# A two-layer GATv2 and gated-FFN kernel: the edge pass shares one Block with the stage behind it, and VectorE takes over part of the weighing of its last nine tiles

## The chip, the cores and the metric

The kernel runs on one core of a Trainium2 chip. The metric is the device time of one execution in microseconds (us), the median of the runs shown.

## The reference

Inputs: node features `x` (20000 x 512, f32) and 10000 edges `src`, `dst`, sorted by `dst`. The steps:

```python
h = layernorm(x)
for l in (0, 1):                         # GATv2, 4 heads of 128 columns
    xl, xr = h @ Wl + bl, h @ Wr + br
    logit = sum_c(att * leaky_relu(xl[src] + xr[dst], 0.2))   # edges and one self loop per node
    alpha = softmax of logit over the edges with the same dst
    h = segment_sum(xl[src] * alpha, dst) + bias
    if l == 0: h = elu(h)
x = x + h
n = layernorm(x)
g = mean over rows of relu(n @ gfc1_w.T + gfc1_b) @ gfc2_w.T + gfc2_b    # 8 gates
W1, b1, W2, b2, ln_g, ln_b: each merged from a base and 8 task vectors
y = relu(n @ W1.T + b1) @ W2.T + b2      # 32 hidden units
out = x + layernorm(n + y) * ln_g + ln_b
```

A node without an incoming edge has its own row `xl` as its result, since its self loop has the whole weight; only nodes that edges point to need softmax and sum.

## The kernel before, in words

Seven stages follow one another, each a function with a Block of its own, in which every engine has its own program: `transform_first` (layer norm and `xl` of layer 0 for 157 tiles of 128 nodes, stored to `rows0`), `edge_pass(0)`, `transform_second` (ELU and `xl` of layer 1, stored to `rows1`), `edge_pass(1)`, `gate` (residual, layer norm, the gate's large matmul), `merge` and `ffn`. Nothing orders the work but the program text of each engine and the waits on semaphores. At a Block's end all engines meet at a barrier. `group` (L91) makes a stage's semaphores and leaves a callback that, when the stage's context closes, runs `clear` (L83): one more Block, in which POOL clears the semaphores one by one while the rest wait. Matmuls are split in high and low parts (three per product), so both transforms keep PE busy.

**The edge pass** (L563 on) works through T = 79 tiles of 128 edges. POOL gathers each tile's rows from `rows` into `ring` (L686, L688); PE transposes the own rows and multiplies them with `wr` (L924, L932, root bias L935); DVE adds, applies the leaky ReLU and reduces to logits (L790 to L807). Tiles form groups of nine (eight groups), then four (tiles 72 to 75) and three (76 to 78). At a group's last tile DVE finds the maxima by scans (`peaks`, L815 to L825), ACT takes exponentials (`exps`, L737) and DVE turns them into shares (`sums_up`, L837 to L842).

Then each tile is weighed and summed: ACT's `weigh` (L741) scales the source rows into `w1` and the own rows into `w2`, four activations each (L744, L746); for each pair of tiles POOL's `add_own` (L690) adds `w2` to `w1` by an accumulating DMA (L696); DVE's `accumulate` adds it to the running sum `acc` (L853, or four instructions L859 at a group's first tile); SP's `store` writes `acc` to `touched` (L666). `weigh` of tile t waits until tile t - WR is accumulated, since `w1` and `w2` are rings of WR = 6 tiles. The step numbers `weigh_at`, `added_at` and `sum_at` place this in each engine's loop; tiles 69 to 78 are accumulated after the loop (`late`). ACT's loop runs, for each step, the copy of the transposed tile (L729), the weighing that is due, and `exps`.

**The end of the edge pass** joins segments that run over the borders of the 128 partitions (each partition holds 79 consecutive edges): DVE picks each partition's first result (L877 to L882), SP sends the partition ends round through DRAM (L671, L674), and DVE, ACT and PE form the weights (L887 to L901, L757, L760, L940) with which PE adds the partition ends up (L945). When every row is stored, POOL fetches the rows to be joined (L713), DVE scales and adds (L908, L913), and POOL scatters the joined rows to `touched` (L717) and waits until they have landed.

**The stage behind it**: in `transform_second` SP loads tiles of `rows` into `vin` (L997, eleven tiles ahead), POOL's `fetch` replaces the rows of touched nodes by those in `touched` (L960, an indirect DMA, one per tile), DVE and ACT form the ELU (L1048, L1026, L1054), PE transposes (L1078) and multiplies (L1093 to L1095), SP stores (L1002). Its multiplication is five tiles behind the first step. `gate` has the same shape with two loads per tile (`g_vin` L1144, `g_xin` L1145), the fetch, and DVE's residual (L1226) at its head, and PE's large matmul (L1285 to L1287). `build` calls the stages; `edge_pass` opens `nc.Block` after making its buffers, as do the others.

Of the kernel before, what the change touches and what calls it, by code (L numbers as in the profile page):

```python
# [5 lines left out]
F32 = mybir.dt.float32  # L6
F32R = mybir.dt.float32r
# [9 lines left out]
H = 4  # L17
# [13 lines left out]
CATCH = 30  # L31
LEAD = 7
# [67 lines left out]
def build(nc, x, xT, xT_rest, src, dst, w, out):  # L100
# [19 lines left out]
    with ctx:  # L120
# [15 lines left out]
        with ExitStack() as gnn:  # L136
            def sb(name, shape, dt=F32):
                return gnn.enter_context(nc.sbuf_tensor(name, shape, dt))

            g["wr"] = sb("wr", [P, KC, D])  # L140
            g["att"] = [sb(f"v_att{l}", [P, D]) for l in range(2)]
            g["shift"] = [sb(f"v_shift{l}", [P, D]) for l in range(2)]
            g["bias_ones"] = sb("bias_ones", [33, P], F32R)
            g["src_row"], g["dst_row"] = sb("src_row", [P, T], I32), sb("dst_row", [P, T], I32)
            for k in ("same", "gap", "start_gap", "first_end"):
                g[k] = sb(k, [P, T])
            g["same_w"], g["gap_w"] = sb("same_w", [P, H * W]), sb("gap_w", [P, H * W + 1])
            g["joins"] = sb("joins", [P, P])
            g["no_join"] = sb("no_join", [P, 1])
            g["join_row"] = sb("join_row", [P, 1], I32)  # L150
            transform_first(nc, g)
            edge_pass(nc, 0, g)
            transform_second(nc, g)
            edge_pass(nc, 1, g)
        with ExitStack() as c:
# [408 lines left out]
def edge_pass(nc, layer, g):  # L564
# [52 lines left out]

    def due(k, at):
        return [t for t in range(T) if at[t] == k]

    with ExitStack() as c:
        def sb(name, shape, dt=F32):
# [22 lines left out]
        s = group(nc, c, f"e{layer}", "w_loaded w_high w_low b_loaded chain ready transposed featT root z leaky product product_own logit "  # L645
                  "bottom exps shares weighted summed trail_set trail_stored others_loaded "
                  "share_exps share_sums share_in share_T share_copied shared joined cleared",
                  stored=AR)
# [4 lines left out]
        block = c.enter_context(nc.Block(no_gpsimd_drain=True))  # L653
# [3 lines left out]
        def _(sp):  # L657
# [19 lines left out]
            sp.wait_ge(s["others_loaded"], 16)  # L677
            for u in range(AR):
# [898 lines left out]
```

## Time and profile before

| what | value |
|---|---|
| runs | 2972.57, 2971.72, 2969.34 us; median 2971.72 |
| profiled execution | 2969.64 us, span 2967.5 us, mean granted clock 0.944 |
| PE / DVE / ACT / POOL busy | 88% / 84% / 50% / 42% of the span |
| `edge_pass(0)` | from about 539 to 1019 us |
| `transform_second` | 1022 to 1554 us |
| `edge_pass(1)` | 1556 to 2036 us |
| `gate` | 2039 to 2592 us |
| PE idle ahead of L940 | 45.96 us, in either layer |

The times of the stages are read from the trace: each ends where its last transfer has landed or POOL begins to clear. The share of busy time is an average over stages that different engines limit; what a change at a seam is worth is read from the seam. All times below count from the start of the profiled execution's span.

### The profile page before, as it was taken

Reading aid. Unit: us, or ns where it says so; the run is one execution under the profiler, and the core shown is the slowest. Engines: PE = TensorE matmul, PEld = TensorE weight load, DVE = VectorE, ACT = ScalarE, POOL = GpSimd, SP = SyncE. Lnnn points to the kernel's source line nnn. Section 1 sums busy time; section 2 is a strip of 40 time slices with the busy share of each in tenths; the row PEclk is TensorE's granted clock in tenths of the full one; section 3 lists DMA queues with packets and bytes.
Section 4 is the critical chain, followed back from the end, with each engine's and each line's share of the span. In section 5 each row is a group of like instructions: output and inputs, shape, how many; then the busy total and the mean of one; then the engine's idle time right before and its main releaser. Section 6 shows DMA issues by size and latency. Waiting matters only on the chain. (4 is left out here: it accounts for less than half of the span.)

```text
span 2967.5 us, 39771 instructions
## 1 busy us (share of the span) xinstructions
PE 2612.9 (88%) x11179; PEld 1789.4 (60%) x11179; DVE 2487.9 (84%) x5383; ACT 1491.6 (50%) x3621; POOL 1242.0 (42%) x1132
## 2 busy tenths in 40 slices
PE   6999999799887099999998989852999999979997
PEld 5777777443333078888874434321788888746665
DVE  7999998699999467777757999985988888369998
ACT  3545555155555333333321655653788778525554
POOL 0012220578885233333317888842333333014444
PEclk8999999899999599999999999975999999989999
DMA  8989999679897578888856889867999999469999
GB/s 324 341 308 321 318 319 347 205 212 253 244 250 202 181 261 275 270 269 264 264 203 196 242 247 253 248 175 252 375 359 349 346 349 348 128 185 250 248 252 174
DMA packets 320436, 787.00 MB, mean 265 GB/s; under 512 B 53744, under 2 KB 54288, under 8 KB 310010
## 3 DMA queue, kind: packets, MB, share of 16 engines
q1 hardware_dynamic: 220152, 539.68, 51.9%
q0 software_dynamic: 97616, 241.01, 33.2%
q10 hardware_dynamic: 2452, 3.79, 0.4%
q8 instruction: 92, 1.51, 0.2%
q14 instruction: 124, 1.02, 0.1%
HBM read 468.08 MB, written 328.75 MB: 269 GB/s over the span
## 5 line engine op out<-in xcount | busy, mean ns | idle before, releaser
L932 PE MATMUL bank<-wr,nT_e 128*128 128x512 f32 x1264 | 594.0, 614 | 69.3 <-DVE z_e L790 58.5
L1093 PE MATMUL bank<-whi,t_hi 128*128 128x512 f32 x1256 | 523.8, 417 | 23.5 <-DVE t_lo L409 23.5
L1094 PE MATMUL bank<-wlo,t_hi 128*128 128x512 f32 x1256 | 498.4, 397 | 0.0
L1095 PE MATMUL bank<-whi,t_lo 128*128 128x512 f32 x1256 | 497.3, 396 | 0.0
L932 PEld LDWEIGHTS bank<-wr,nT_e 128*128 128x128 f32 x1264 | 234.9, 196 | 325.3 <-issue 270.6
L960 POOL DMA_INDIRECT vin<-touched,node_slot x157 | 171.1, 1090 | 331.8 <-DMA vin<-rows 313.0
L960 POOL DMA_INDIRECT g_vin<-touched,node_slot x157 | 175.2, 1116 | 322.0 <-DMA g_xin<-in_x 299.6
L1093 PEld LDWEIGHTS bank<-whi,t_hi 128*128 128x128 f32 x1256 | 237.8, 189 | 72.2 <-issue 16.7
L686 POOL DMA_INDIRECT ring_e<-rows,dst_row x158 | 209.6, 1327 | 165.3 <-POOLq L84 130.3
L1095 PEld LDWEIGHTS bank<-whi,t_lo 128*128 128x128 f32 x1256 | 237.8, 189 | 57.6
L1094 PEld LDWEIGHTS bank<-wlo,t_hi 128*128 128x128 f32 x1256 | 238.7, 190 | 44.3
L1285 PE MATMUL bank<-g_hi,whi 128*128 128x512 f32 (+1 forms) x640 | 263.0, 411 | 0.0
L1452 POOL DMA_DIRECT2D out<-f_y x157 | 135.6, 864 | 293.5 <-DVE f_y L1488 290.6
L1032 ACT CAST t_hi<-bank 128x512 fp32r<-128x512 f32 (+1 forms) x157 | 91.5, 583 | 329.4 <-PE bank L1095 329.3
L1287 PE MATMUL bank<-g_lo,whi 128*128 128x512 f32 (+1 forms) x640 | 251.8, 394 | 0.0
L1286 PE MATMUL bank<-g_hi,wlo 128*128 128x512 f32 (+1 forms) x640 | 251.1, 392 | 0.0
L744 ACT ACTIVATE w_e<-ring_e,lg_e 128x128 f32<-128x128 f32 x632 | 201.4, 391 | 93.2 <-DVE lg_e L842 46.9
L701 POOL TENSOR_TENSOR z_e<-z_e,v_att 128x512 f32<-128x512 f32 x158 | 203.0, 1285 | 99.0 <-DVE z_e L796 98.3
L1061 DVE TENSOR_TENSOR t_lo<-bank,t_hi 128x512 fp32r<-128x512 f32 (+1 forms) x157 | 108.1, 688 | 153.4 <-PE bank L1095 153.4
L729 ACT COPY nT_e<-bank 128x512 f32<-128x512 f32 x158 | 91.6, 580 | 269.7 <-PE bank L924 269.7
L299 POOL DMA_INDIRECT ordered<-pair,place x79 | 76.8, 972 | 353.6 <-DVE place L461 353.6
L790 DVE TENSOR_TENSOR z_e<-bank,ring_e 128x1024 f32<-128x1024 f32 x158 | 192.1, 1216 | 20.2 <-PE bank L935 14.0
(242 smaller groups left out, 5874.3 us busy)
## 6 DMA issues: line engine op xcount, KB each, us to landing
rows<-t_row SPq DMA_DIRECT2D x312, 512.0 KB, 3.8
touched<-acc_e SPq DMA_DIRECT2D x158, 256.0 KB, 4.5
xin<-in_x SPq DMA_DIRECT2D x156, 256.0 KB, 4.7
xTin<-in_xT SPq DMA_DIRECT2D x156, 256.0 KB, 3.6
w_e<-w_e POOLq DMA_DIRECT2D x78, 512.0 KB, 4.9
vin<-rows SPq DMA_DIRECT2D x156, 256.0 KB, 4.0
g_vin<-rows SPq DMA_DIRECT2D x156, 256.0 KB, 5.8
g_xin<-in_x SPq DMA_DIRECT2D x156, 256.0 KB, 6.4
```

The costliest lines, as they stand in the source:

```text
L686: pool.indirect_dma_start(ring[:, u, 0:2, :].rearrange("p a d -> p (a d)"), None, whole, bass.IndirectOffsetOnAxis(g["dst_row"][:, t:t + 1 ...
L701: pool.tensor_tensor(z[:, b, 0, :], z[:, b, 0, :], att[:, :], ALU.mult).then_inc(s["product_own"], 1)
L744: act.activation(w1[:, b, h * C:(h + 1) * C], ring[:, u, 2, h * C:(h + 1) * C], ACT.Copy, scale=share_of(lg, SRC, t, h))
L790: dve.tensor_tensor(z[:, b, :, :], psR[t % 2][:, :].unsqueeze(1).to_broadcast([P, 2, D]), ring[:, u, 1:3, :], ALU.add).then_inc(s["z"], 1)
L932: pe.matmul(psR[b][:, :], nT[:, b, cc, :], wr[:, cc, :], start=(cc == 0), stop=False)
L960: pool.indirect_dma_start(to, None, g["touched"][layer][:, :], bass.IndirectOffsetOnAxis(g["node_slot"][0:r, t:t + 1].bitcast(U32), 0), bo ...
L1093: pe.matmul(ps, hi[:, cc, :], whi[:, cc, :], start=(cc == 0), stop=False)
L1094: pe.matmul(ps, hi[:, cc, :], wlo[:, cc, :], start=False, stop=False)
L1095: last = pe.matmul(ps, lo[:, cc, :], whi[:, cc, :], start=False, stop=(cc == KC - 1))
L1285: pe.matmul(psG[cc][:, 0:n], whi[:, k, cols], hi[:, b, k, 0:n], start=(k == 0), stop=False)
L1286: pe.matmul(psG[cc][:, 0:n], wlo[:, k, cols], hi[:, b, k, 0:n], start=False, stop=False)
L1287: last = pe.matmul(psG[cc][:, 0:n], whi[:, k, cols], lo[:, b, k, 0:n], start=False, stop=(k == KC - 1))
```

## The change

`edge_pass`, `transform_second` and `gate` now receive their semaphores and the Block from `build`. `edge_pass(0)` and `transform_second` write into one Block, `edge_pass(1)` and `gate` into another, so each engine runs on from the one stage's program into the other's with no barrier and no clearing between; the semaphores of both stages are cleared behind the shared Block. SP no longer waits at the edge pass's end for its stores. `add_bias1` and `g_unit_bias` are allocated first, so `vin`, `g_vin` and `g_xin` lie in memory that the edge pass's `ring` has left, and SP loads into them behind its last stores.

In the edge pass, tiles 71, 73, 75 and 77 (`helped`) are weighed by DVE with two instructions (`weigh_too`) instead of eight activations on ACT; POOL's `add_own` then waits for both engines. In ACT's loop `exps` stands ahead of the weighing of the same step.

```diff
+TAIL = 9
...
         transform_first(nc, g)
+        with ExitStack() as c:
+            signals, second = edge_signals(nc, c, 0), second_signals(nc, c)
+            block = c.enter_context(nc.Block(no_gpsimd_drain=True))
+            edge_pass(nc, 0, g, signals, block)
+            transform_second(nc, g, second, block)
+        both = ExitStack()
+        signals, gating = edge_signals(nc, both, 1), gate_signals(nc, both)
+        block = both.enter_context(nc.Block(no_gpsimd_drain=True))
+        edge_pass(nc, 1, g, signals, block)
+        gnn.close()
...
-                gate(nc, g, inputs)
+                gate(nc, g, inputs, gating, block)
+                both.close()
                 merge(nc, g, inputs)
...
+    helped = [t for t in range(T - TAIL, T) if t % 2]
+
+    def helped_to(t):
+        return len([q for q in helped if q <= t])
...
                 store(t)
-            sp.wait_ge(s["others_loaded"], 16)
-            for u in range(AR):
-                sp.wait_ge(s["stored"][u], 16 * len(range(u, T, AR)))
...
-                pool.wait_ge(s["weighted"], t + 1)
+                pool.wait_ge(s["weighted"], t + 1 - helped_to(t))
+                need(pool, s["weighted_too"], helped_to(t))
...
-                for t in due(k, weigh_at):
-                    weigh(t)
                 if 0 <= k < T:
                     exps(k)
+                for t in due(k, weigh_at):
+                    if t not in helped:
+                        weigh(t)
...
+            def weigh_too(t):
+                i, u, b = group_of[t], t % R, t % WR
+                shares = columns2(lg, i)[:, :, :, t - first[i] + 1].unsqueeze(3).to_broadcast([P, 2, H, C])
+                dve.wait_ge(s["shares"], i + 1)
+                need(dve, s["summed"], t - WR + 1)
+                dve.tensor_tensor(heads(w1[:, b, :]), heads(ring[:, u, 2, :]), shares[:, SRC, :, :], ALU.mult)
+                dve.tensor_tensor(heads(w2[:, b, :]), heads(ring[:, u, 1, :]), shares[:, OWN, :, :], ALU.mult).then_inc(s["weighted_too"], 1)
...
-            for t in late[:-3]:
-                accumulate(t)
+            for k in range(T, steps):
+                for t in due(k - 1, weigh_at):
+                    if t in helped:
+                        weigh_too(t)
+                for t in due(k, sum_at):
+                    if t in late[:-3]:
+                        accumulate(t)
```

**POOL at the seam of layer 0.** Before, from the last pair's `add_own` over the row fetch, the scatter, the clearing (L88) and the next stage's first fetch:

```order
L696 DMA w_e<-w_e 128x1024 [waits e0_weighted] x5
L696 DMA w_e<-w_e 128x512 [waits e0_weighted]
L713 DMA w_e<-touched,join_row 128x512 [waits e0_stored3,e0_stored2,e0_stored4,e0_stored1,e0_stored5,e0_stored0,e0_cleared]
L717 DMA touched<-w_e,join_row 10112x512 [waits e0_joined]
L621 UNCONDITIONAL_BRANCH [waits join_stored]
L85 UNCONDITIONAL_BRANCH [waits barrier_Pool_Activation_PE_DVE_SP_gather]
L88 ISA x36
L84 UNCONDITIONAL_BRANCH
L1008 UNCONDITIONAL_BRANCH [waits barrier_Pool_Activation_PE_DVE_SP_gather]
L960 DMA vin<-touched,node_slot 128x512 [waits t1_loaded0]
```

And now, in the changed kernel's own line numbers:

```order
L712 DMA w_e<-w_e 128x1024 [waits e0_weighted]
L712 DMA w_e<-w_e 128x1024 [waits e0_weighted_too,e0_weighted] x4
L712 DMA w_e<-w_e 128x512 [waits e0_weighted_too,e0_weighted]
L729 DMA w_e<-touched,join_row 128x512 [waits e0_stored3,e0_stored2,e0_stored4,e0_stored1,e0_stored5,e0_stored0,e0_cleared]
L733 DMA touched<-w_e,join_row 10112x512 [waits e0_joined]
L1044 UNCONDITIONAL_BRANCH [waits join_stored]
L993 DMA vin<-touched,node_slot 128x512 [waits t1_loaded0]
```

The two barriers and the clearing between the scatter and the first fetch are gone from this place; the wait for the scatter (`join_stored`) is still there.

**SP at the same seam**, from the last nine stores of the edge pass on. Before:

```order
L674 DMA z_e<-trails 128x1024 [waits e0_trail_stored]
L666 DMA touched<-acc_e 128x512 [waits e0_summed] x9
L621 UNCONDITIONAL_BRANCH [waits e0_stored3,e0_stored2,e0_stored4,e0_stored1,e0_stored5,e0_stored0,e0_others_loaded]
L992 UNCONDITIONAL_BRANCH [waits barrier_Pool_Activation_PE_DVE_SP_release]
L997 DMA vin<-rows 128x512 x12
L1002 DMA rows<-t_row 128x1024 [waits t1_left]
```

And now:

```order
L692 DMA z_e<-trails 128x1024 [waits e0_trail_stored]
L684 DMA touched<-acc_e 128x512 [waits e0_summed] x9
L1028 UNCONDITIONAL_BRANCH
L1033 DMA vin<-rows 128x512 x12
L1038 DMA rows<-t_row 128x1024 [waits t1_left]
```

The twelve loads of the next stage stand right behind the last store, with no wait between.

**DVE in the tail of the edge pass**, after the picked results are reduced (`picked_e`). Before, six of the late accumulations follow one another:

```order
L882 TENSOR_REDUCE picked_e<-nT_e 128x8 [waits e0_chain]
L853 SCALAR_TENSOR_TENSOR acc_e<-acc_e,same,w_e 128x512 [waits e0_stored3,e0_summed,w_added1,e0_chain]
L853 SCALAR_TENSOR_TENSOR acc_e<-acc_e,same,w_e 128x512 [waits e0_summed,e0_stored4,w_added2]
L853 SCALAR_TENSOR_TENSOR acc_e<-acc_e,same,w_e 128x512 [waits e0_summed,e0_stored5,w_added2]
L859 SCALAR_TENSOR_TENSOR acc_e<-acc_e,lg_e,w_e 128x128 [waits e0_summed,e0_stored0,w_added0]
```

Now `weigh_too` (L867, L868) of tiles 73 and 75 stands among them:

```order
L910 TENSOR_REDUCE picked_e<-nT_e 128x8 [waits e0_chain]
L867 TENSOR_TENSOR w_e<-ring_e,lg_e 128x512 [waits e0_summed,e0_shares,e0_chain]
L868 TENSOR_TENSOR w_e<-ring_e,lg_e 128x512
L878 SCALAR_TENSOR_TENSOR acc_e<-acc_e,same,w_e 128x512 [waits e0_summed,e0_stored3,w_added1]
L878 SCALAR_TENSOR_TENSOR acc_e<-acc_e,same,w_e 128x512 [waits e0_summed,e0_stored4,w_added2]
L867 TENSOR_TENSOR w_e<-ring_e,lg_e 128x512 [waits e0_summed,e0_shares]
L868 TENSOR_TENSOR w_e<-ring_e,lg_e 128x512
L878 SCALAR_TENSOR_TENSOR acc_e<-acc_e,same,w_e 128x512 [waits e0_summed,e0_stored5,w_added2]
```

Tile 73's pair stands ahead of the accumulations of tiles 69 and 70, tile 75's ahead of that of tile 71. Tile 71's pair stands earlier, ahead of the last group's `sums_up` and two accumulations, and tile 77's behind that of tile 72.

## Rows read from the trace of the kernel before

**Rows 1.** Stretches: us; PE, PEld, DVE, ACT, POOL busy (x); PEclk, DMA share, GB/s.

```profile
957.00:1043.28 86.28, 7.24 (x28) 5.40 (x29) 44.36 (x117) 33.59 (x105) 21.46 (x21) 0.52 0.62 181
1043.28:1551.00 507.72, 507.53 (x2498) 415.07 (x2496) 350.53 (x617) 170.20 (x306) 160.34 (x148) 1.00 0.79 261
1974.00:2083.27 109.27, 17.88 (x56) 10.70 (x57) 70.78 (x186) 50.53 (x138) 29.23 (x28) 0.52 0.73 234
2083.27:2588.00 504.73, 504.73 (x2493) 413.93 (x2491) 416.05 (x1021) 387.03 (x904) 156.60 (x140) 1.00 0.94 327
```

**Rows 2.** Timeline of ACT, layer 0's tail: start, us, instruction, idle before and releaser.

```profile
968.39 1.28 ACT L744 ACTIVATE w_e<-ring_e,lg_e 128x128 f32<-128x128 f32 x4 [2.94 <-DVE acc_e L859]
...
980.08 0.21 ACT L737 ACTIVATE lg_e<-lg_e 128x32 f32<-128x32 f32 x1
```

**Rows 3.** Timeline of DVE, the same tail.

```profile
975.74 0.75 DVE L853 SCALAR_TENSOR_TENSOR acc_e<-acc_e,same,w_e 128x512 f32<-128x512 f32 x1 [1.76 <-DMA w_e<-w_e]
980.33 0.17 DVE L837 TENSOR_TENSOR lg_e<-lg_e,total_e 128x4 f32<-128x4 f32 x1 [3.83 <-ACT lg_e L737]
...
985.38 2.52 DVE L853 SCALAR_TENSOR_TENSOR acc_e<-acc_e,same,w_e 128x512 f32<-128x512 f32 x3
...
996.37 1.64 DVE L853 SCALAR_TENSOR_TENSOR acc_e<-acc_e,same,w_e 128x512 f32<-128x512 f32 x2 [6.31 <-DMA w_e<-w_e]
...
1000.13 0.69 DVE L892 TENSOR_TENSOR z_e<-z_e,best_e 128x512 f32<-128x512 f32 x1
...
1005.91 1.64 DVE L853 SCALAR_TENSOR_TENSOR acc_e<-acc_e,same,w_e 128x512 f32<-128x512 f32 x2
```

**Rows 4.** Timeline of POOL, SP, DVE and PE over the first seam.

```profile
971.13 0.88 POOL L696 DMA_DIRECT2D w_e<-w_e  x1 [4.43 <-ACT w_e L746]
...
988.96 0.86 POOL L696 DMA_DIRECT2D w_e<-w_e  x1 [7.64 <-ACT w_e L746]
...
1022.03 6.91 SPq L997 DMA_DIRECT2D vin<-rows  x12
...
1027.64 1.02 POOL L960 DMA_INDIRECT vin<-touched,node_slot  x1 [10.05 <-DMA vin<-rows]
...
1040.83 0.43 DVE L1048 TENSOR_SCALAR mn<-vin 128x512 f32<-128x512 f32 x1 [1.08 <-DMA vin<-touched,node_slot]
...
1043.28 0.78 PE L1093 MATMUL bank<-whi,t_hi 128*128 128x512 f32 x1
```

**Rows 5.** Lines L621 and L88 (one clearing): count, ns min/median/max, first and last start.

```profile
L621 POOLq COMPARE_BRANCH  x2: 41/42/44, 1019.2 to 2036.2; - x2
...
L88 POOLq EVENT_SEMAPHORE_RANGE_CLEAR  x36: 37/38/43, 1019.5 to 1021.8; - x36
```

**Rows 6.** DMA issues from 955 to 1045: count, KB each, median us to landing.

```profile
wr<-in_Wr ACTq DMA_DIRECT2D x1, 1024.0 KB, 12.8
...
vin<-touched,node_slot POOLq DMA_INDIRECT x11, 5.7
...
w_e<-touched,join_row POOLq DMA_INDIRECT x1, 3.2
```

**Rows 7.** DMA issues, from 1045 to 1500 (first) and from 1974 to 2090.

```profile
vin<-touched,node_slot POOLq DMA_INDIRECT x140, 3.4
...
g_vin<-touched,node_slot POOLq DMA_INDIRECT x19, 6.4
```

**Rows 8.** Timeline over the second seam: the head of the gate.

```profile
2044.12 1.02 POOL L960 DMA_INDIRECT g_vin<-touched,node_slot  x1 [9.46 <-DMA g_xin<-in_x]
...
2045.45 1.02 POOL L960 DMA_INDIRECT g_vin<-touched,node_slot  x1 [0.31 <-issue]
...
2051.06 0.69 DVE L1226 TENSOR_TENSOR g_x<-g_xin,g_vin 128x512 f32<-128x512 f32 x1 [0.90 <-DMA g_vin<-touched,node_slot]
```

**Rows 9.** Timeline of ACT and PE at the end of a group of nine in layer 0.

```profile
837.69 0.27 ACT L737 ACTIVATE lg_e<-lg_e 128x80 f32<-128x80 f32 x1 [4.65 <-DVE lg_e L825]
837.87 0.57 ACT L729 COPY nT_e<-bank 128x512 f32<-128x512 f32 x1
...
841.86 2.05 PE L932 MATMUL bank<-wr,nT_e 128*128 128x512 f32 x2 [2.47 <-DVE z_e L790]
```

More of the change, by code:

```diff
@@ L135, in build @@
         g["banks"] = [ctx.enter_context(nc.psum_tensor(f"bank{i}", [P, D], F32)) for i in range(8)]
[L136 to L154, printed above, removed]
+        gnn = ExitStack()
@@ new lines, in sb @@
+        def sb(name, shape, dt=F32):
+            return gnn.enter_context(nc.sbuf_tensor(name, shape, dt))
+        g["wr"] = sb("wr", [P, KC, D])
+        g["att"] = [sb(f"v_att{l}", [P, D]) for l in range(2)]
+        g["shift"] = [sb(f"v_shift{l}", [P, D]) for l in range(2)]
+        g["bias_ones"] = sb("bias_ones", [33, P], F32R)
+        g["src_row"], g["dst_row"] = sb("src_row", [P, T], I32), sb("dst_row", [P, T], I32)
+        for k in ("same", "gap", "start_gap", "first_end"):
+            g[k] = sb(k, [P, T])
@@ L561, in _, with edge_signals, edge_pass @@
             pipeline(n_tiles, [(digits_across, 6), (look_up, 4), (multiply, 2), (histogram, 0), (offset_sums, 0), (tails_across, 0)])
-def edge_pass(nc, layer, g):
+def edge_signals(nc, c, layer):
+    return group(nc, c, f"e{layer}", "w_loaded w_high w_low b_loaded chain ready transposed featT root z leaky product product_own logit "
+              "bottom exps shares weighted weighted_too summed trail_set trail_stored others_loaded "
+              "share_exps share_sums share_in share_T share_copied shared joined cleared",
+              stored=AR)
+def edge_pass(nc, layer, g, s, block):
     T, w = g["T"], g["w"]
@@ L643, in edge_pass @@
         picked = nT[:, :, :, :].rearrange("p b c n -> p (b c n)")[:, 0:2 * H * T].rearrange("p (a h t) -> p a h t", a=2, h=H)
[L645 to L648, printed above, removed]
         got, got0 = g["gathered"], list(g["gathered_before"])
@@ L962, in fetch_over, with second_signals, transform_second @@
                             bounds_check=P * g["T"] - 1, oob_is_err=False).then_inc(sem, 16)
-def transform_second(nc, g):
+def second_signals(nc, c):
+    return group(nc, c, "t1", "vectors_loaded shifted wr_loaded negative exps features transposed high low multiplied left",
+              loaded=VR, stored=VR)
+def transform_second(nc, g, s, block):
     N, w = g["N"], g["w"]
@@ L978, in sb @@
             return c.enter_context(nc.sbuf_tensor(name, shape, dt))
+        add_bias = sb("add_bias1", [P, D])
         vin = sb("vin", [P, VR, D])
@@ L1096, in multiply_split, with gate_signals, gate @@
     return last
-def gate(nc, g, inputs):
+def gate_signals(nc, c):
+    return group(nc, c, "g", "b_loaded x1 stats aggregated scale inverted offset normed transposed high low multiplied units "
+              "summed weights_set norms_loaded norm_merged norms shifted", loaded=GX, stored=OR, stored_T=2)
+def gate(nc, g, inputs, s, block):
     N, w, x = g["N"], g["w"], g["x"]
@@ L1136, in gate @@
             g["gathered_before"][t % GX] += 16
-        block = c.enter_context(nc.Block(no_gpsimd_drain=True))
         @block.sync
```

17 lines of the change are left out of this document (9 added, 8 removed).

## Prediction

> **What bounds the kernel now.** I read the busy time by stretch first. Behind either seam PE limits: it is busy for 507.53 of 507.72 us in `transform_second` and for 504.73 of 504.73 in `gate`, at clock 1.00 [rows 1]. A stage that starts earlier therefore ends earlier by as much. In the seams PE hardly works: 7.24 of 86.28 us before the first matmul of `transform_second`, 17.88 of 109.27 before that of `gate`, at a mean clock of 0.52, and no engine is busy for over two thirds of it [rows 1]. A seam is a chain of waits, and what the change is worth is what it takes out of that chain. The sum is made against the profiled execution, 2969.64 us, which lies 2.08 under the median of 2971.72.
>
> The timelines of ACT, DVE and POOL give the chain of layer 0; layer 1 repeats it 1017 us later. ACT weighs tiles 69 to 73 one behind the other, from 968.39 to 980.08, and only then takes the exponentials of the last group [rows 2]: 11.69/5 = 2.34 us a tile. DVE waits 3.83 us for them, begins the shares at 980.33, and reaches the late accumulations at 985.38 [rows 3]. Tiles 74 and 75 hang on an accumulating DMA that POOL starts at 988.96, when ACT has weighed tile 75 [rows 4]; DVE waits 6.31 us for it and ends them at 996.37 + 1.64 = 998.01 [rows 3]. Then come the weights of the joins and tiles 76 to 78, which end at 1005.91 + 1.64 = 1007.55. The row fetch, the scaling and the scatter follow; the scatter has landed when POOL branches at 1019.2 [rows 5]. Barrier, 36 clears and barrier bring SP's first load at 1022.03, POOL's first fetch waits for it until 1027.64, and the first matmul starts at 1043.28 [rows 4, 5].
>
> **The change, part by part.**
>
> *(a) The tail.* With tiles 71 and 73 off ACT, the last exponentials come at 968.39 + 2 x 2.34 = 973.1. They are no longer what DVE waits for: the accumulation of tile 68 stands ahead of the shares on DVE and waits for an add that was issued at 971.13 and landed at 975.74, so it ends at 976.49 [rows 3, 4]. The shares then begin 980.33 - 976.5 = 3.8 us earlier, and the picking (5.05 us as before) ends at 981.5. One instruction of `weigh_too` is priced at 0.69, as a product of 128x512 on DVE [rows 3]; its other end is 1.17, half of ACT's 2.34. DVE then does tile 73 (1.4, to 982.9), accumulates 69 and 70 (0.82 each, to 984.5) and does tile 75 (to 985.9). Tile 74 is long done on ACT, so POOL's add for this pair starts at 986.2 and lands 4.6 us later (as the one of 971.13 did) to 7.4 us later (988.96 to 996.37): 990.8 to 993.6. The pair 72 and 73, tile 77 and their sums keep DVE to 991.1, so tiles 74 and 75 end at 992.7 to 995.2 instead of 998.01, a gain of 5.3 to 2.8. I take 3.9, near the middle and the size of the step in the shares. With 1.17 for each of the four instructions ahead of that add, 1.9 of the lower gain is lost: ends -5.3 and -0.9. The 9.54 us from there to 1007.55 stay: ACT's tiles 76 and 78 and DVE's 77 are done within the chain of the joins.
>
> *(b) Loads beside the joins.* From the last accumulation to the landed scatter takes 1019.2 - 1007.55 = 11.65 us. Now the next stage's twelve loads and `wr` run beside the last store, the row fetch and the scatter. Gathers landed in 5.7 us in the crowded seam and in 3.4 in the steady stage, 6.4 in the gate's head [rows 6, 7]: +2.3 and +3.0 for a transfer. For three in a chain that is 6.9 and 9.0; zero is the other end. I take half, +3.5 and +4.5, since the last store and the row fetch go out while the loads only begin.
>
> The Trainium skill, "DMA: Bandwidth & Descriptors", section "Issuing engines are not separate DMA queues", says that transfers started by ScalarE, SyncE or GpSimd run on the same 16 DMA engines and interleave; this speaks against pulling loads forward into a chain of small transfers. Taken to its end it is rival 2, at the time given there. The same page, section "Queues, rings and completion order", says that an engine takes turns between queues packet by packet; by that term (b) would be near zero, as in rival 4. The trace of before does not show loads and join together.
>
> *(c) Barrier, clears, first load.* POOL goes from the landed scatter straight to the first fetch, whose load landed long before. Layer 0: 1027.64 - 1019.2 = 8.4, less 0.2 to issue, gives -8.2. Layer 1: 2044.12 - 2036.2 = 7.9, so -7.7 [rows 4, 5, 8].
>
> *(d) The lead-in.* From the first fetch to the first matmul took 15.64 us, since fetches waited for loads. The last one needed was the fifth, whose tile DVE takes at 1040.83, 2.45 before that matmul [rows 4]. With the loads there, fetches follow every 1.3 us (2044.12 to 2045.45) [rows 8]: 4 x 1.3 + 4.0 to land + 2.45 = 11.65, so -4.0; with 5.7 and 3.4 to land, -2.3 and -4.6. In the gate the first fetch to DVE's residual took 6.94 us [rows 8]; at 4.0 it is -2.9, at 6.4 and 3.4 -0.5 and -3.5. Its next 32 us, from there to the first matmul at 2083.27, are paced by DVE tile by tile and stay.
>
> *(e) Clears moved.* They are not saved. The edge pass's clearing now stands behind `transform_second` and behind `gate`, where nothing covers it: 2.3 us between first and last of 36 [rows 5] and a barrier, 2.5, at most the 2.83 from 1019.2 to 1022.03. Twice: +5.0.
>
> *(f) Exponentials ahead of the weighing.* At five group ends in each layer a weighing of 2.34 moves from the time in which ACT waits 4.65 us for DVE to behind the exponentials, ahead of the next copy [rows 9]. The copy then ends at 837.69 + 0.27 + 2.34 + 0.57 = 840.9, and PE's next root product starts at 841.86, held by DVE: 1.0 us of cover, cost nothing.
>
> **Sum.** Layer 0: -3.9 + 3.5 - 8.2 - 4.0 = -12.6. Layer 1: -3.9 + 4.5 - 7.7 - 2.9 = -10.0. With +5.0: **-17.6**, so 2952.0, and against the median **2954.1 us**. With all ends favourable: -18.1 - 16.5 + 5.0 = -29.6 (2942.1); with all against: -4.5 - 0.1 + 5.7 = +1.1 (2972.8).
>
> **The rivals.**
>
> *1. The copies come late (slower).* If a copy of (f) is later than its 1.0 us of cover, the edge pass, which then has no slack between PE and DVE, loses up to the whole weighing at each group end: 10 x 2.34 = 23.4, net +5.8, **2977.5**. It decides from a copy that ends more than 1.0 us behind 840.9. For it: ACT runs its queue strictly in order. Against: the same pitch at all ten ends. Chance 4%.
>
> *2. The join waits for the loads.* The loads pulled forward lie ahead of the row fetch, and it lands only with them. The first load before went out at 1022.03 and `wr`, issued by ACT within 1 us of it, landed after 12.8 [rows 4, 6]: 13.7 us for the batch. Starting at 1003.7 it is done at 1017.4, while the row fetch (3.2 us alone [rows 6], 2.9 behind the last sum) would land at 1009.8: (b) is 7.6; in the gate, with half as many loads again, about 10. Then 4.1 and 5.5 are lost: -8.0, **2963.7**. For it: the DMA share in the gate is 0.94 [rows 1]. Against: different queues, few rows. Chance 14%.
>
> *3. The tail does not shorten.* DVE's products, or adds that still take 7.4 us beside stores, use up what ACT gives back: -17.6 + 7.8 = -9.8, **2961.9**. For it: DVE is the engine that accumulates, and now weighs as well. Chance 15%.
>
> *4. No contention.* (b) is zero: -25.6, **2946.1**. For it: the row fetch is small and has a queue of its own. Chance 15%.
>
> *5. The seam does not close.* The first fetch stays behind a wait as long as the old one, and only the moved clears are left: no gain, 2972 to 2977. The order of POOL's instructions speaks against it. Chance 2%.
>
> The forecast has 50%.
>
> **How the numbers follow.** Forecast and rivals 2 to 4 hold 94% and all lie more than 0.2% (5.9 us, about what a measurement of this kernel can tell from no change) under the median, but rivals 2 and 3 by only 2 to 4 us more, and they may come together; of their 29 I count 8 as no difference, with half of rival 5. Faster 0.86, same 0.09, slower 0.05. The range of 2943 to 2966 takes in rivals 2 to 4 and leaves out 1, 5 and the outer ends.
>
> **What would show it.** In the changed profile: no clears between edge pass and next stage, and two clearings behind `transform_second` and `gate`; the last group's exponentials near 973; tile 78 accumulated near 1003.7; the scatter landed near 1019; the first fetch within 1 us of it; the first matmul near 1030.7; `gate`'s first near 22.6 us less the 2.5 of a clearing, so 20.1 us earlier than 2083.27; steady stretches of 507 and 505 us as before. The prediction is wrong if the row fetch or scatter takes over 8 us, if PE's root products wait for L729's copies, or if the products of `weigh_too` take over 1.2 us each.

## The result: 0.2% faster, a third of what was forecast

The changed kernel took 2966.43 us (median of 20 runs, 2962.99 to 2971.22) against 2972.53 for the kernel before: ratio 0.998, interval [0.9974, 0.9986]. That is 6.1 us less where 17.6 were forecast, and 0.4 us outside the range. The profiled execution took 2965.63 us, its span 2963.6 (before 2967.5).

The timelines of ACT, DVE and PE in the profile of the changed kernel, the tail of layer 0 first. A tail is counted from the end of PE's last root product, which is the first line before the change and the second now, to the end of tile 78's sum:

```profile
956.35 0.50 PE L935 MATMUL bank<-root_bias_e,bias_ones 33*128 33x512 f32 x1
```
```profile
958.48 0.50 PE L968 MATMUL bank<-root_bias_e,bias_ones 33*128 33x512 f32 x1
```

```profile
975.22 0.21 ACT L753 ACTIVATE lg_e<-lg_e 128x32 f32<-128x32 f32 x1
```
```profile
975.14 0.68 DVE L867 TENSOR_TENSOR w_e<-ring_e,lg_e 128x512 f32<-128x512 f32 x1
...
977.88 0.75 DVE L878 SCALAR_TENSOR_TENSOR acc_e<-acc_e,same,w_e 128x512 f32<-128x512 f32 x1 [0.79 <-DMA w_e<-w_e]
978.55 0.16 DVE L854 TENSOR_TENSOR lg_e<-lg_e,total_e 128x4 f32<-128x4 f32 x1
...
993.03 1.14 DVE L884 SCALAR_TENSOR_TENSOR acc_e<-acc_e,lg_e,w_e 128x128 f32<-128x128 f32 x4 [4.73 <-DMA w_e<-w_e]
...
996.77 1.63 DVE L878 SCALAR_TENSOR_TENSOR acc_e<-acc_e,same,w_e 128x512 f32<-128x512 f32 x2 [0.74 <-DMA w_e<-w_e]
...
1006.31 1.64 DVE L878 SCALAR_TENSOR_TENSOR acc_e<-acc_e,same,w_e 128x512 f32<-128x512 f32 x2
...
1021.80 0.87 DVE L941 TENSOR_SCALAR w_e<-w_e,gain_e 128x128 f32<-128x128 f32 x4 [13.19 <-DMA w_e<-touched,join_row]
```
```profile
1039.43 0.78 PE L1129 MATMUL bank<-whi,t_hi 128*128 128x512 f32 x1
```

POOL's timeline of the same stretch, with the adds of the pairs (72, 73) and (74, 75), the row fetch, the scatter and the first fetch:

```profile
985.43 0.86 POOL L712 DMA_DIRECT2D w_e<-w_e  x1 [7.58 <-DVE w_e L868]
988.17 0.86 POOL L712 DMA_DIRECT2D w_e<-w_e  x1 [1.88 <-DVE w_e L868]
...
1015.69 1.12 POOL L729 DMA_INDIRECT w_e<-touched,join_row  x1 [17.82 <-DMA touched<-acc_e]
1024.66 1.06 POOL L733 DMA_INDIRECT touched<-w_e,join_row  x1 [7.85 <-DVE w_e L946]
1028.23 1.03 POOL L993 DMA_INDIRECT vin<-touched,node_slot  x1 [2.50 <-DMA touched<-w_e,join_row]
```

The DMA issues from 1004 to 1030 (count, KB each, median us to landing):

```profile
vin<-rows SPq DMA_DIRECT2D x12, 256.0 KB, 7.4
wr<-in_Wr ACTq DMA_DIRECT2D x1, 1024.0 KB, 8.4
touched<-acc_e SPq DMA_DIRECT2D x3, 256.0 KB, 7.1
...
w_e<-touched,join_row POOLq DMA_INDIRECT x1, 6.1
touched<-w_e,join_row POOLq DMA_INDIRECT x1, 2.6
```

ACT's load of `wr`, which stands ahead of those three stores, and POOL's row fetch, scatter and first fetch in seam 2, where tile 78's sum ended at 2020.91:

```profile
1005.23 0.46 ACTq L1057 DMA_DIRECT2D wr<-in_Wr  x1
```
```profile
2023.84 1.11 POOL L729 DMA_INDIRECT w_e<-touched,join_row  x1 [13.10 <-DMA touched<-acc_e]
2033.46 1.06 POOL L733 DMA_INDIRECT touched<-w_e,join_row  x1 [8.51 <-DVE w_e L946]
2039.11 1.02 POOL L993 DMA_INDIRECT g_vin<-touched,node_slot  x1 [4.59 <-DMA touched<-w_e,join_row]
```

Up to the shares the steps came as forecast: 978.55, which answers to 980.33 in [rows 3], in an edge pass that stood 2.1 us later in this profile. The adds of the last pairs then landed after 993.03 - 985.43 = 7.6 and 996.77 - 988.17 = 8.6 us. Behind tile 78's sum (1007.95) the row fetch was issued 7.7 us later instead of 2.9, and DVE had its row after 6.1 us instead of 3.2. The first fetch stood 0.9 us behind the landed scatter, with its loads there. Read in the same way from the two profiles, us from step to step:

| step | seam 1 before, after | seam 2 before, after |
|---|---|---|
| PE's last root product to tile 78's sum (tail) | 50.70, 48.97 | 50.69, 48.28 |
| to the row fetch's issue | 2.91, 7.74 | 2.87, 2.93 |
| to DVE scaling the row | 3.21, 6.11 | 3.33, 6.76 |
| to the scatter's issue | 2.86, 2.86 | 2.85, 2.86 |
| to the first fetch | 11.11, 3.57 | 10.52, 5.65 |
| to DVE's first tile | 6.85, 3.40 | 6.94, 3.37 |
| to the first matmul | 8.79, 7.80 | 32.21, 32.11 |
| sum | 86.43, 80.45 | 109.41, 101.96 |

Three terms lie outside the seams. From the last matmul of `transform_second` to SP's next instruction 5.88 became 8.42, from the gate's last to the next matmul 5.85 became 8.71: the moved clearings, +5.4. The gate's matmul stretch grew from 507.83 to 509.85. The last root product of layer 0 came at 958.98 instead of 956.85, mostly from the unchanged first stage; over the profiles of all kernels run here it lies between 956.2 and 959.0, so this says nothing of the change. Without it, the two seams, the clearings and the gate give -6.0 - 7.4 + 5.4 + 2.0 = -6.0, near the 6.1 by which the medians differ.

### The profile page after: what moved, and what is told of

It reads as the page before. It is cut to its first block and busy times, and to the rows that moved or that the text cites. A ratio compares the mean times of both kernels' runs of the same rounds, so it can differ in the third digit from the quotient of the medians.

```text
span 2963.6 us, 39697 instructions
## 1 busy us (share of the span) xinstructions
PE 2617.9 (88%) x11179; PEld 1791.7 (60%) x11179; DVE 2496.6 (84%) x5399; ACT 1472.7 (50%) x3557; POOL 1243.8 (42%) x1132
## 5 line engine op out<-in xcount | busy, mean ns | idle before, releaser
L965 PE MATMUL bank<-wr,nT_e 128*128 128x512 f32 x1264 | 594.2, 614 | 69.5 <-DVE z_e L807 58.6
L760 ACT ACTIVATE w_e<-ring_e,lg_e 128x128 f32<-128x128 f32 x600 | 191.2, 391 | 76.6 <-DVE acc_e L878 27.3
```

What stands on the lines that cost most here:

```text
L760: act.activation(w1[:, b, h * C:(h + 1) * C], ring[:, u, 2, h * C:(h + 1) * C], ACT.Copy, scale=share_of(lg, SRC, t, h))
L965: pe.matmul(psR[b][:, :], nT[:, b, cc, :], wr[:, cc, :], start=(cc == 0), stop=False)
```

## The experiments

Each edits the changed kernel or the run named. Times are medians, ratios are to the kernel before on the same chip, with their interval. The runs come from several chips, on which the kernel before took 2969.70 to 2972.53 us, so two runs are compared by their ratios and by the steps in their profiles, and not by a microsecond or two between their medians. The diffs show the lines that matter; the rest is said beside them.

**The tail: no help from VectorE.**

```diff
-TAIL = 9
+TAIL = 0
```

> The changed kernel with no tile weighed by VectorE (all of the last nine on ScalarE again). The tail is counted from the end of the last root product on PE to the end of tile 78's sum: 50.7 us before and 49.0 in the changed kernel in layer 0, 50.7 and 48.3 in layer 1. Theory: VectorE's help gives these 1.7 and 2.4 us, so the tail goes back to 50.7 in both layers and the kernel is 4 us slower than the changed one, about 2970 us. Rival: the gain comes from the exponentials that now stand ahead of the weighing; then the tail stays at 48 to 49 and the time at 2966.

2964.67 us, 0.998 [0.9971, 0.9989]; tails 48.5 and 48.5. The rival holds: without VectorE's weighing the tail is as short. The add of tiles 74 and 75 even leaves a little earlier here, 28.4 us behind the last root product instead of 29.2 with the help, and lands after 993.86 - 984.96 = 8.9 us, though the add before it had landed when it left (the first of DVE's lines waits for that one, the second for this):

```profile
984.96 0.86 POOL L712 DMA_DIRECT2D w_e<-w_e  x1 [3.81 <-ACT w_e L762]
```
```profile
984.84 1.14 DVE L884 SCALAR_TENSOR_TENSOR acc_e<-acc_e,lg_e,w_e 128x128 f32<-128x128 f32 x4 [1.16 <-DMA w_e<-w_e]
...
993.86 1.64 DVE L878 SCALAR_TENSOR_TENSOR acc_e<-acc_e,same,w_e 128x512 f32<-128x512 f32 x2 [7.00 <-DMA w_e<-w_e]
```

**The tail: ACT's old order.**

```diff
-                if 0 <= k < T:
-                    exps(k)
                 for t in due(k, weigh_at):
                     if t not in helped:
                         weigh(t)
+                if 0 <= k < T:
+                    exps(k)
```

> The changed kernel with ACT's loop in the old order again (weighing ahead of the exponentials); VectorE still weighs four tiles. Without VectorE's help and with the new order the last exponentials started 18.6 us behind PE's last root product and the tail took 48.5 us. Theory A (either part alone frees the exponentials, and then the adding DMAs bound the tail): the exponentials start at about 18.6 here too, the tail stays at 48 to 49 us and the time at about 2965. Theory B (the order alone made the gain): they start at 20 or later, the tail is back at 50 to 50.7 in both layers, and the kernel takes 4 us more, about 2970.

2965.59 us, 0.9985 [0.9976, 0.9994]; exponentials 18.7 us behind the last root product, tails 48.9 and 48.3. Theory A: either part does, and the second adds nothing, although it brings the exponentials 2.4 us further forward (16.24).

**The tail: an earlier broadcast.** `others` is sent ahead of the store of tile 69.

```diff
-                if t == late[1]:
                     sp.wait_ge(s["trail_stored"], 16)
                     sp.dma_start(others.rearrange("p q a h -> p (q a h)"),
```

> The changed kernel, but SP sends the broadcast of the partition ends (z_e<-trails, 512 KB) as soon as they are stored, ahead of the store of tile 69 instead of behind it, some 2 us earlier. Theory (the two adds that end the tail, 7.6 and 8.6 us to land where 4.6 was forecast, share the DMA engines with this broadcast): they land in 5 to 7 us, the tail shortens by 1 to 2 us in each layer, about 2963 us. Rival (the two adds slow each other, or the stores do): the tail stays at 49.0 and 48.3 and the time at 2966.

2964.4 us, 0.9979 [0.997, 0.9988]; tails 47.13 and 47.15, so 1.8 and 1.1 us shorter. In its DMA issues from 976 to 998 the adds land in a median of 6.4 us (in the changed kernel 7.6 from 978 to 1000):

```profile
w_e<-w_e POOLq DMA_DIRECT2D x3, 512.0 KB, 6.4
z_e<-trails SPq DMA_DIRECT2D x1, 512.0 KB, 3.8
```

The adds bound the tail, and the broadcast is part of what slows them; 4.6 is not reached. The gain is read from the profile alone: the ratio is no better than the changed kernel's 0.998 by more than the noise. That these two adds slow each other, as the rival has it, does not explain the 8.9 us of the run without help, where the first had landed before the second left. The stores, and the adds of tiles 76 to 78, which left 4.7 and 7.0 us behind it there, are not ruled out; no run moves them.

**The join: wr late.** The load moves into `exps` of `transform_second`.

```diff
+                if t == 20:
+                    act.dma_start(g["wr"][:, :, :], weight_view(w["Wr1"])).then_inc(s["wr_loaded"], 16)
```

> The changed kernel, but ACT issues the 1 MB load of wr (needed only by the next edge pass) at the 21st tile of transform_second instead of ahead of the last stores. Theory (contention with ACT's loads): in the first seam the row fetch was issued 7.7 us after tile 78's sum instead of 2.9, because the last store shared the DMA engines with wr; without it 2.9 to 4 us, so the join ends 4 to 5 us earlier and the kernel takes about 2961.5 us; the second seam does not change. Rival (SP's loads alone hold the join up): the row fetch still goes out 7 us or more after the last sum, and the time stays at 2966.

2961.3 us, 0.9969 [0.9958, 0.998]. POOL's timeline (tile 78's sum ended at 1005.89):

```profile
1009.31 1.12 POOL L729 DMA_INDIRECT w_e<-touched,join_row  x1 [13.49 <-DMA touched<-acc_e]
1018.92 1.06 POOL L733 DMA_INDIRECT touched<-w_e,join_row  x1 [8.50 <-DVE w_e L946]
1022.48 1.03 POOL L993 DMA_INDIRECT vin<-touched,node_slot  x1 [2.50 <-DMA touched<-w_e,join_row]
```

The row fetch is issued 3.4 us behind the sum instead of 7.7, so `wr` made that wait; SP's loads still hold its landing at 6.8, 0.7 more than before the edit. Seam 1 is 3.6 us shorter, seam 2 unchanged (102.2).

**The join: loads held until the row is fetched.** Ahead of the loads; in the gate the same wait has the count 32, since the semaphore counts on from layer 0:

```diff
+            sp.wait_ge(g["row_fetched"], 16)
```

> The changed kernel, but SP holds the next stage's loads until the row fetch of the join has landed, in both seams. Theory (contention with SP's loads): the row fetch lands in 3.3 us again instead of 6.1 and 6.8; in the first seam its issue is still late, since wr still loads; the scatter meets the loads; the first loads land before the scatter does, so nothing is lost behind it. Some 3 us less in each seam at best, 2960 to 2964 us. Rival (the row fetch is slow for another reason, such as the shared Block): it still takes 6 to 7 us and the kernel gets slower than 2966 by the later loads.

2968.02 us, 0.9993 [0.9984, 1.0002]; row landed in 3.25 and 3.32 us as the theory said. But the first fetch came 7.95 and 7.79 us behind the scatter's issue instead of 3.57 and 5.65. In its DMA issues from 1010 to 1035 the scatter, 2.6 us in the changed kernel, now meets the loads:

```profile
w_e<-touched,join_row POOLq DMA_INDIRECT x1, 3.2
touched<-w_e,join_row POOLq DMA_INDIRECT x1, 7.0
```

The expected gain of 3 us a seam went into the next transfer, and the seams took 82.6 and 103.5 us instead of 80.5 and 102.0.

**The join: loads in the tail.** SP's first 12 (18) loads go out behind the store of tile 75, buffers laid out in the free part of `ring`, `wr` late:

```diff
+            for t in range(VR):
+                load(t)
+            g["last_stores"]()
```

> The changed kernel with the next stage's first loads (12 and 18) issued behind the store of tile 75 instead of that of tile 78, into memory that the ring has left by then (the buffers of the next stages are laid out in another order for it), and wr loaded late as in the run above. Theory (contention): the loads land while VectorE works on the join's weights, so the chain from tile 78's sum to the landed scatter is 11.7 us again instead of 19.4 and 17.3, with the rest of the seam as in the changed kernel: 7.7 and 5.6 us less, about 2953 us. Rival (the join is slow for another reason): 19.4 and 17.3 stay, and so does 2966 us.

2968.42 us, 0.9993 [0.9984, 1.0002]. Both theories fail: the row took 3.27 and 3.09 us as when alone, but its fetch went out 10.9 and 12.4 us behind the sum, since the last stores now had the loads ahead of them. From the sum to the landed scatter it was 19.7 and 21.0 us: the rival's 19.4 in seam 1, but not for another reason than the loads. Its DMA issues from 995 to 1020:

```profile
touched<-acc_e SPq DMA_DIRECT2D x5, 256.0 KB, 8.3
...
w_e<-touched,join_row POOLq DMA_INDIRECT x1, 3.2
```

**The join: few loads, then the rest.** `wr` late, and SP's loads in two parts (in the gate three tiles and the counts 32); then the same with the earlier broadcast.

```diff
+            sp.wait_ge(g["row_fetched"], 16)
+            for t in range(5):
+                load(t)
+            sp.wait_ge(g["join_stored"], 16)
```

> The changed kernel with wr loaded late, and SP issues the first five tiles' loads of transform_second (three tiles' of the gate, six loads) when the row fetch has landed, and the others when the scatter has. Theory (whatever is in flight when a step of the join needs the DMA engines delays it by its own transfer time, and only the loads needed first are worth having in flight): row fetch issued 3 to 3.5 us behind tile 78's sum, landed in 3.3, scatter to first fetch 3.6 to 4.5 instead of 7.9 with all loads held, and the first DVE instruction 3.4 behind the fetch: 7 us less in the first seam and 5 in the second than in the changed kernel, 2953 to 2956 us. Rival (any load beside the scatter delays it as twelve did): scatter to first fetch 7 to 8 in both seams, and the time not below 2962.

> The run above with the earlier broadcast as well. If both theories hold the gains add up: 1 to 2 us in each tail more than the run above, 2950 to 2954 us. If the broadcast does not matter it equals the run above.

2964.28 us, 0.9978 [0.9969, 0.9987], and 2961.96, 0.9969 [0.9958, 0.9981]. In the first of the two the row landed in 3.1 us in both seams, but the scatter to the first fetch took 5.7 and 5.5 and the first fetch to DVE 5.8 and 7.0, against 3.4 in the changed kernel; in the second 3.2 in both, then 6.2 and 5.6, and 7.4 and 6.4. Neither theory in full: even five or six loads slow the scatter, and the held ones slow the fetches.

**The join: three parts.** `wr` late, the earlier broadcast, and the edit below (in the gate the parts end at tiles 3 and 5). "The run above" in this expectation is the run with wr late and the earlier broadcast, which stands below this one.

```diff
+            for t in range(VR):
+                if t == 5:
+                    sp.wait_ge(g["row_fetched"], 16)
+                if t == 9:
+                    sp.wait_ge(s["negative"], 1)
+                load(t)
```

> The run above, with the loads of the next stage in three parts: those of five tiles (three in the gate) behind the last store, those up to tile 9 (5) when the row fetch has landed, the rest when VectorE has taken the first tile. Theory (each load in flight costs the step beside it its own transfer time, and between the steps DVE and POOL leave some 3 us free): row fetch landed in 3.3 to 4.5 us instead of 6.8, scatter to first fetch 3.6 to 5 us, the lead-in as before it: 2 to 4 us less than the run above in the first seam and as much in the second, 2952 to 2956 us. Rival (the loads' 8 us of DMA time have to be paid somewhere between the last sum and the first matmul): what the row fetch gains is lost at the scatter or at the first tiles, and the time is 2958 to 2960 us.

2961.52 us, 0.9967 [0.9954, 0.9979]. The rival: row 4.7 and 5.7 us, scatter to fetch 3.9 and 3.8, and then 10.6 us to the first matmul instead of 7.9 and 36.5 instead of 32.1 in the next run.

**wr late and the earlier broadcast.** The edits of these two runs together.

> The changed kernel with wr loaded late and the earlier broadcast of the partition ends, the two edits that each made it faster alone (4.3 us in the first seam; 1.8 and 1.1 us in the two tails). Theory (they act in different places): the gains add up, first seam about 75 us from PE's last root product to the first matmul instead of 80.5, second about 100.9 instead of 102; 7 to 8 us less than the changed kernel, about 2959 us. Rival (the DMA time saved in the tail comes back beside the join): no faster than wr late alone, 2961 us.

2958.96 us, 0.9958 [0.9945, 0.9972]; seams 75.0 and 101.0. The gains add up: the two runs with one edit each had 3.6 and 1.4 us less in seam 1 than the changed kernel, 0.2 more and 1.2 less in seam 2, which makes 75.5 and 101.0.

**The shared Block alone.** Ahead of the next stage's loads, on SP (in the gate with 32) and on ACT:

```diff
+            sp.wait_ge(g["join_stored"], 16)
...
+            act.wait_ge(g["join_stored"], 16)
```

> The changed kernel, but SP's and ACT's loads of the next stage wait until the scatter of the join has landed: what is left of the change at the seams is the shared Block alone, without loads beside the join. Theory (the barriers and the clearing between took 2.8 us at each seam, and the moved clearing gives 2.5 back; the rest of the changed kernel's gain at the seams was loads done early): join 2.9, 3.3 and 2.9 us and the scatter 2.7 as before, then 5 to 6 us to the first fetch as before; against the kernel before only the tails' 1.7 and 2.4 us are left, about 2967 us or a little more. Rival (the shared Block itself is what pays, loads or not): 2962 or less, since the join is no longer held up.

2968.33 us, 0.9987 [0.9978, 0.9996]; row fetch issued 2.9 us behind the sum in both seams, DVE has the row 3.2 and 3.1 us later, 8.6 and 7.1 from scatter to fetch. The theory: seams 81.6 and 104.0, so 4.8 and 5.4 less than before, of which the tails gave 1.6 and 2.4; the 3.3 and 3.0 left are paid back by the clearings. In the changed kernel, with the loads early, the seams without their tails are 4.2 and 5.0 shorter than before: all that the early loads bring is 1.0 and 2.1 us.

**The clearings within the next stage**, on the run with wr late and the broadcast:

```diff
                 fetch_over(pool, g, 0, vin[0:r, u, :], t, r, replaced[u])
+                if t == 40:
+                    for q in every(g["edge_signals"]):
+                        pool.sem_clear(q)
```

> The run with wr late and the earlier broadcast (2959.0 us), and POOL clears the edge pass's semaphores within the next stage, behind its 41st fetch, instead of in a Block of its own behind that stage. Theory (the moved clearings cost 2.5 us each because nothing covers them, as the forecast priced them; within the stage POOL waits most of the time): about 5 us less, 2954 us; from the last matmul of transform_second to SP's first instruction of the next edge pass 2.5 us less than in the changed kernel. Rival (POOL's fetches are late behind the clears and PE waits): PE shows a gap behind the 41st tile, and less than half is gained.

2953.66 us, 0.9946 [0.9932, 0.9959]. PE shows no gap: from the first to the last matmul `transform_second` took 508.24 us against 508.18 without the edit. Behind the gate, too, the wait for the next matmul is back from 8.70 to 5.84. The clears of the edge pass in the line's view (count, ns, first and last start), and SP's first instruction of the next edge pass, 5.87 us behind the last matmul (before the change 5.88):

```profile
L1057 POOLq EVENT_SEMAPHORE_RANGE_CLEAR  x37: 37/38/43, 1133.6 to 1136.2; - x37
```
```profile
1545.15 0.25 SPq L683 DMA_DIRECT2D w_e<-in_br  x1
```

Against the changed kernel's one stretch of two clearings:

```profile
L89 POOLq EVENT_SEMAPHORE_RANGE_CLEAR  x72: 37/38/42, 1549.8 to 1554.8; - x72
```

**No help, once the broadcast is out of the way.** The run with wr late and the broadcast, with `TAIL = 0` as above.

> The run with wr late and the earlier broadcast (2959.0 us, tails of 47.2 and 47.1 us), with all tiles weighed on ScalarE again. Theory (either part frees the exponentials, and the tail is bound by the adding DMAs behind them, with or without VectorE's help): the tails stay within 0.7 us of 47.2 and 47.1 and the time at 2959. Rival (VectorE's help was hidden by the broadcast and shows once that is out of the way): the tails go back to 48.5 us or more and the time to 2961.5 or more.

2957.03 us, 0.9956 [0.9942, 0.9969], which does not differ from 0.9958 with the help; tails 46.7 and 46.6, 0.5 us shorter than with it. The theory.

**The gate's buffers.** On the run with the hidden clearings:

```diff
-        unit_bias = sb("g_unit_bias", [P, KC])
+        unit_bias = sb("g_unit_bias", [P, D])[:, 0:KC]
```

> The run with the hidden clearings (2953.7 us), and the 16 bytes per partition of g_unit_bias, which the change put ahead of the gate's other buffers, are given 2048 bytes, so that the buffers behind it are moved by a whole tile instead of by 16 bytes. From the gate's first matmul to its last took 507.8 us before and 509.7 to 510.1 in every run of the changed kernel's family, with or without loads beside the join; the matmuls of the transform, whose buffers moved by a whole tile, did not get longer. Theory (PE reads the moved buffers more slowly, because of where they begin): 507.8 us again, and 2951.8 us in all. Rival (the longer stage comes from something else, such as its earlier start): 509.7 stays, and 2953.7.

2952.22 us, 0.994 [0.9926, 0.9953], the fastest kernel here; the stretch took 508.63 us. That is one profile, between the two expectations, with 1.1 of the 1.9 us back. But the stretch ends with the products of the last tile, of 32 rows, and these have to be taken apart. The groups by form from 2100 to 2500 us, at a granted clock of 1.00 in both, first without and then with the edit:

```profile
L1338 PE MATMUL bank<-g_lo,whi 128*128 128x512 f32 x493 | 195.7, 397 | 0.0
```
```profile
L1338 PE MATMUL bank<-g_lo,whi 128*128 128x512 f32 x496 | 195.6, 394 | 0.0
```

With the edit more products fit into the same 400 us: 1488 of the three kinds together instead of 1480, before the change 1489. The means by kind say less, since the ends of matmuls are modelled: the products of `g_hi` with `whi` stayed at 417 in both, before the change they took 414. The first product of the last tile, in the same two runs:

```profile
2567.21 0.18 PE L1336 MATMUL bank<-g_hi,whi 128*128 128x32 f32 x1
```
```profile
2564.53 0.18 PE L1336 MATMUL bank<-g_hi,whi 128*128 128x32 f32 x1
```

From the gate's first matmul (2063.85 and 2063.54) to there it is 503.36 and 500.99 us, with the clock alike at the head (0.69 and 0.72 from 2060 to 2070). Before the change it was 501.46, in the changed kernel 504.43, and 503.2 to 504.6 in the other runs made from it. So the wide products lost all or nearly all of their delay with the edit, and the theory holds for them. What is left is behind them: the last tile's products took 7.64 us with the edit and 6.39 without (before the change 6.37, in the changed kernel 5.42). In the run with the edit the granted clock was 1.00 up to 2565 us and 0.74 from 2565 to 2570, and from 2567.4 on the products start every 0.21 us instead of every 0.11: with PE busy without a break the clock fell from its upper level (2.4 GHz) to the lower (1.2 GHz). Without the edit this came 4.2 us into the last tile instead of 2.8, in the changed kernel not before its end. Why it came earlier stays open.

## Why the prediction was wrong, step by step

The forecast's terms against what the profiles give, in us:

| term | forecast | measured |
|---|---|---|
| (a) tail, two layers | -3.9, -3.9 | -1.7, -2.4 |
| (b) loads beside the joins | +3.5, +4.5 | +7.7, +5.6 |
| (c) barrier, clears, first load | -8.2, -7.7 | -7.5, -7.0 |
| (d) lead-in | -4.0, -2.9 | -4.4, -3.6 |
| (e) clears moved | +5.0 | +5.4 |
| (f) exponentials first | 0 | 0 |
| gate's matmul stretch | not there | +2.0 |
| sum | -17.6 | -5.9 |

For (b) the scatter's landing is read from POOL's branch behind it: 1027.3 in seam 1, so 1027.3 - 1007.95 = 19.35 against 11.65; in seam 2 the first fetch less the same 0.93, 17.3 against 11.7. That 0.93 also takes the place of the 0.2 in (c). The 2.1 us by which layer 0's edge pass stood later is left out, as above.

**(a) failed at the landing of the adds.** "POOL's add for this pair starts at 986.2 and lands 4.6 us later ... to 7.4": it started at 988.17 - 2.13 = 986.0 on the forecast's clock and landed after 8.6. The add of the pair ahead of it took 7.6 and held DVE for 4.73 us, so that DVE, in the forecast busy with this pair and tile 77 to 991.1, was so to 993.9 on the same clock. The shares came 3.9 us earlier and VectorE's product took 0.68, both as forecast, but a step that comes earlier sends its adds into the broadcast and the stores. The earlier broadcast gave back 1.8 and 1.1, so it is part of the cause; what the rest is, the stores or the adds behind, stays open. Of the two parts of the edit either alone gives the gain (runs without help and with the old order), and the four tiles weighed by VectorE are worth nothing beside it, with or without the earlier broadcast; the forecast took the two as one. Rival 3 thus held for about half of its price: 3.7 us of its 7.8, by the adds and not by DVE's products.

**(b) failed in size and in its list of transfers.** "I take half ... since the last store and the row fetch go out while the loads only begin" was wrong twice. ACT's 1 MB load of `wr` goes out ahead of the last stores, at 1005.2, since ACT is done with the join by then: it alone cost the last store 4.3 us, 3.6 of them in the seam (wr late), and seam 2, which has no such load, shows none of it. And the row fetch is not protected by having another queue: 6.1 to 6.8 us beside the loads, 3.1 to 3.3 without, in all the runs that held them until it had landed. Step by step, seam 1 lost 4.8 at the last store, 2.9 at the row fetch and nothing at the scatter, which landed in 2.6 us as before; seam 2 lost 0.1, 3.4 and 2.1, its scatter taking 4.7. So the reason held for the last store of seam 2, and for the row fetch in neither. Rival 2's price, 7.6, was that of seam 1 to 0.1 us, but by luck, since its mechanism was only half of it; in seam 2 it had 10 for 5.6.

The Trainium skill's rule that transfers interleave on the same DMA engines whoever starts them ("DMA: Bandwidth & Descriptors", section "Issuing engines are not separate DMA queues") holds here: a load started by ACT delayed stores started by SP by 4.3 us and loads by SP a fetch by POOL by 3. The turn-taking by packets that the same page describes in "Queues, rings and completion order" does not make a small transfer cheap: rival 4, which leaned on it, is ruled out by the row fetch, 6.1 and 6.8 us beside the loads.

**(c), (d), (e) and (f) held** within 0.7 us a seam. But (b), (c) and (d) are not separate gains and costs: with loads held back until the scatter landed, the shared Block saved 3.3 and 3.0 us at the seams, and the clearings it moved cost 2.5 and 2.9, so alone it is worth next to nothing, and the early loads, from which most of (c) and (d) comes, lost in (b) all but 3.1 us of what they gained. Clearing within the stage took the 2.5 and 2.9 away again, as the profile shows at both places. The medians say 5.3 (2958.96 and 2953.66), but on two chips; against the kernel before on each the runs take 12.4 and 16.0 us less, a gain of 3.7, and the intervals of the ratios overlap. (f): the waits of PE's root products stayed (58.6 us against 58.5 on DVE), and from SP's first load of layer 1 to the last root product 417.53 us against 417.17. Rival 1 is out, and so is rival 5: the first fetch stood 0.9 us behind the landed scatter.

**The gate's stretch** was a loss with no step: "A stage that starts earlier therefore ends earlier by as much" did not hold, since the wide products took 3.0 us longer and the last tile 1.0 less. Moving the buffers by a whole tile took the delay of the wide products away, all or nearly all of it.

None of the signs by which the prediction was to be called wrong came: row fetch and scatter stayed under 8 us, the root products did not wait for the copies, and a product of `weigh_too` took 0.68. They did not look at the wait ahead of the row fetch nor at the landing of the adds. The places did: the gate's first matmul came 8.7 us earlier instead of 20.1. Rivals 2 and 3 "may come together", the forecast said, and in part they did; with both at their full price its sum is 2971.5, outside its range.

What the forecast missed is thus 3.7 in the tails, 5.3 in the joins, 2.0 in the gate and 0.7 in small ones: 11.7 of 17.6.

## What to carry to other kernels

Where a stage's end is a chain of small dependent transfers, loads pulled forward beside it are not free: list what each engine, the idle ones too, issues ahead of the chain's next transfer, and keep back whatever the next stage does not need first (`wr` was needed some 500 us later). Moving loads to another place of the chain moves their cost with them; here holding them all, sending few ahead, or sending them in parts each gave it back at the next step, and only a load taken out of the seam was a gain. And work that is moved out of a seam, such as clearing, is saved only if it is put where something covers it: the version with wr late, the early broadcast, the clearing within the stage and the gate's buffers put back took 2952.22 us, ratio 0.994 to before.

## What the runs showed of the hardware

The time of PE's matmuls depended a little on where their buffers begin: with 16 bytes per partition ahead of the gate's buffers its wide products took 503.36 us, with 2048 bytes 500.99, at a granted clock of 1.00 from 2100 to 2500 us in both. The last three stores of the first edge pass landed 7.1 us after their issue with 1.5 MB of ACT's loads ahead of them, 2.6 us with 0.5 MB and 2.0 us before the change, with none (medians). An accumulating DMA of 512 KB landed in 4.6 us at one place of the tail (971.13 to 975.74 before the change) and in 8.9 at another, with the broadcast, stores and later adds beside it. Clearing 37 semaphores took 2.6 us of POOL's time within the stage, and 72 took 5.0 behind it.
